# Two-layer convolution and spectral kernel on eight cores: preparation by channel quarters in a ring of five buffers, convolution input by one transfer per shift up to the mixing, constants behind the first quarter

**Trace summary.** One profiled execution on the slowest core, in us unless ns is written; L12 is line 12 of the kernel. 1 busy time (PEld: TensorE's weight loads), 2 busy tenths in 40 slices (PEclk: granted clock), 3 DMA queues, 4 the chain that ended last, 5 costly groups with the idle time before them and its releaser, 6 DMA issues. The chain is left out here.

```text
span 910.7 us, 21076 instructions; the slowest of 8 cores (887.9 to 910.7 us)
## 1 busy us (share of the span) xinstructions
PE 602.2 (66%) x9250; PEld 373.3 (41%) x9250; DVE 394.4 (43%) x756; ACT 329.5 (36%) x425; POOL 257.1 (28%) x430
## 2 busy tenths in 40 slices
PE   0188499459985996774284683567755677567645
PEld 0043454234643372452163462434433444345535
DVE  3748858434853271461421613233322324342217
ACT  0101104684246124763275472134433433334100
POOL 4000002640222023773543634133153314440000
PEclk9998588668675766665598695777877878979778
DMA  9844606941393528634649557999999989988658
GB/s 282 267 112 154 217 1 139 297 132 28 62 297 94 97 43 243 204 116 94 111 141 233 140 174 219 297 262 306 303 298 304 285 270 319 317 276 300 263 121 278
DMA packets 86484, 184.37 MB, mean 202 GB/s; under 512 B 48568, under 2 KB 66744, under 8 KB 77048
## 3 DMA queue, kind: packets, MB, share of 16 engines
q1 hardware_dynamic: 77032, 83.32, 34.6%
q10 hardware_dynamic: 9360, 99.70, 33.6%
HBM read 152.32 MB, written 30.68 MB: 201 GB/s over the span
## 5 line engine op out<-in xcount | busy, mean ns | idle before, releaser
L328 PE MATMUL conv_ps<-xs,ws 128*32 128x256 f32 x2048 | 174.7, 496 | 43.5 <-DMA ident<-in_ident 12.6
L285 ACT COPY xs<-xs 32x2512 f32<-32x2512 f32 x64 | 146.4, 2287 | 71.7 <-POOL xs L261 62.8
L304 DVE COPY xs<-xs 64x2504 f32<-64x2504 f32 x50 | 80.3, 1608 | 208.8 <-ACT xs L285 208.7
L328 PEld LDWEIGHTS conv_ps<-xs,ws 128*32 128x32 f32 x2048 | 75.3, 137 | 130.2 <-issue 74.7
L1460 PE MATMUL m_ps<-xt,xr 128*32 128x64 f32 x4224 | 80.2, 235 | 46.6 <-issue 44.3
L276 POOL TENSOR_TENSOR ws<-bands,ch_mask 128x256 f32<-128x256 f32 x128 | 86.9, 695 | 71.0 <-DMA bands<-band 71.0
L1460 PEld LDWEIGHTS m_ps<-xt,xr 128*32 128x32 f32 x4224 | 72.8, 120 | 59.3 <-issue 57.0
L706 DVE BATCH_NORM_STATS2 stats<-xt 128x6 f32<-128x256 f32 x256 | 84.8, 410 | 24.2 <-DMA xt<-in_x_pix 24.2
L253 POOL COPY xs<-rim 32x144 f32<-32x144 f32 x64 | 26.1, 408 | 239.6 <-DMA xs<-in_x_steps 239.4
L794 DVE STREAM_TRANSPOSE xt<-xt 128x1024 f32<-128x1024 f32 x64 | 73.0, 1206 | 0.0
L923 PE MATMUL z_ps<-xt,kws 32*64 32x512 f32 x1024 | 67.2, 679 | 4.3 <-DVE kws L748 4.3
(11 more groups left out here) (132 smaller groups left out, 675.2 us busy)
## 6 DMA issues: line engine op xcount, KB each, us to landing
xt<-in_wts ACTq DMA_DIRECT2D x31, 2048.0 KB, 12.3
xt<-in_x_pix ACTq DMA_DIRECT2D x11, 2048.0 KB, 14.2
xs<-in_x_steps SPq DMA_DIRECT2D x64, 315.0 KB, 6.2
y_rest<-stage SPq DMA_DIRECT2D x48, 256.0 KB, 5.7
xt<-in_x_pix SPq DMA_DIRECT2D x5, 2048.0 KB, 18.2
bands<-band SPq DMA_DIRECT2D x16, 512.0 KB, 14.0
spec<-xh SPq DMA_DIRECT2D x2, 2112.0 KB, 11.1
y_blk<-stage SPq DMA_DIRECT2D x16, 256.0 KB, 3.3
```

The costliest lines, as they stand in the source:

```text
L285: self.nc.scalar.copy(self.xs[QP:2 * QP, n % XR, :, 0:ERUN - 1], self.xs[0:QP, n % XR, :, 1:ERUN]).then_inc(self.copied, 1)
L304: self.nc.vector.tensor_copy(self.xs[2 * QP:4 * QP, n % XR, :, 0:ERUN - 2], self.xs[0:2 * QP, n % XR, :, 2:ERUN]).then_inc(self.shifted, 1)
L328: ins = self.nc.tensor.matmul(self.ps[n % 2][QP * q:QP * (q + 1), part], lhs, rhs, start=s == 0, stop=s == 1)
```

**Starting point.**

- profiled execution's own time: 912.6 us
- its span (slowest core, core 3): 910.7 us; other cores 887.9 to 903.9 us
- PE busy: 602.2 us, 66% of the span, granted clock 0.769
- DVE / ACT / POOL busy: 394.4 / 329.5 / 257.1 us
- DMA: 184.37 MB, mean 202 GB/s; 300 GB/s at a share of 0.98 from 640 to 680 us
- first mean product of image 0 on PE: 38.69 us
- last convolution product in `prepare`: 422.49 us
- first statistics product of `forward`: 448.97 us
- first product of `mix`: 565.05 us

**Task.**

```python
# x: (16, 512, 64, 64) fp32
# layer 0, on g = group_norm(x, 32 groups)
key = softmax(einsum('bchw,oc->bohw', g, K_w) + K_b, over the 4096 pixels)   # 49 maps
f = einsum('bcn,bnk->bck', g, key).reshape(b, c, 7, 7)
f = einsum('bcij,oc->boij', f, conv0_w) + conv0_b
f = relu((f - mean) / sqrt(var + eps) * ln_w + ln_b)
f = einsum('bcij,oc->boij', f, conv1_w) + conv1_b
x = x + depthwise_conv(g, f, 7x7, pad 3)          # a filter of its own for each image and channel
# layer 1, on v = group_norm(x, 32 groups): 64 channels of either end
x = x + real(ifft2(concat(einsum(fft2(v)[:, :64], w1), 0, einsum(fft2(v)[:, -64:], w2))))
```

**Modification.**

`x_pix` is laid out by quarters of the channels, not of the pixels. A quarter's statistics, its 1/std and its part of the logits follow as soon as that quarter is in; the five buffers form a plain ring (`slot_of`), and a quarter's buffer is free after its own gather, which has products of 128 columns in place of 512. The first load is one quarter, then the constants, then the rest. Filters are ready 38 slots after an image's start (31 for the last), so `prepare` holds 18 convolution steps in place of 24 and `forward` 18 in place of 13. For these 36 steps `xs` is filled by four transfers of 315 KB, one for each shift, and the copies on ACT and DVE are left out; the other 28 keep one transfer and the copies. Rims are set after the shifts, on all partitions. Loads of `xt` carry a limit of 4096 on a piece.

```diff
+PIECE = 4096
...
-PERIOD, SPAN = 16, 26
+PERIOD, SPAN, LAST_SOONER = 16, 38, 7
 START = [PERIOD * _b for _b in range(IMGS)]
 READY = [_s + SPAN for _s in START]
-CONV_AT = (1, 11, 12, 13, 14, 15)
-LAST_CONV_AT = (16, 18, 20, 21, 23, 24, 25)
-SHIFT_FROM = START[-1] + 11
+READY[-1] -= LAST_SOONER
+RIMMED = [_s + PERIOD + 1 for _s in START]
+CONV_AT = (7, 11, 13, 14)
+LAST_CONV_AT = (17, 23, 24, 25, 26, 27, 28, 29, 30, 31)
 
...
-PE_AT = {0: ["mean"], 1: ["var"], 2: ["logits0"], 3: ["logits1"], 4: ["logits2"], 5: ["logits3", "rims", "logit_bias"],
-         7: ["peer_max", "eturn0", "eturn1"], 8: ["gather0", "eturn2"], 9: ["gather1", "eturn3"], 10: ["gather2"],
-         11: ["gather3", "total"], 12: ["taps"], 13: ["conv0"], 17: ["ln_mean"], 19: ["ln_var"], 22: ["conv1"],
-         25: ["bias_fold"]}
...
+PE_AT = {2: ["mean0"], 4: ["var0"], 7: ["mean1"], 8: ["var1", "logits0"], 9: ["mean2"], 10: ["logits1"], 11: ["var2"],
+         12: ["mean3", "logits2"], 13: ["var3"], 15: ["logits3", "logit_bias", "rims"], 17: ["peer_max"],
+         18: ["eturn0", "eturn1", "eturn2", "eturn3", "total"], 19: ["gather0"], 20: ["gather1"], 21: ["gather2"],
+         22: ["gather3"], 23: ["taps"], 24: ["conv0"], 26: ["ln_mean"], 28: ["ln_var"], 32: ["conv1"], 39: ["bias_fold"]}
...
+LAST_AT = {26: 25, 27: 26, 28: 26, 29: 27, 30: 27, 31: 27, 32: 28, 35: 28, 36: 29, 37: 30, 38: 31, 39: 32}
+DENSE_AT = 14
+IMAGE_AT = {START[-1] + 11: 0, START[-1] + 20: 1, START[-1] + 30: 2}
...
-PLACES = [("var", 0), ("rows", 0, 4), ("rows", 0, 11), ("columns", 0, 1), ("columns", 0, 6), ("pair", 1), ("pair", 1), ("mean", 1),
-          ("var", 1), ("rows", 1, 7), ("columns", 1, 2), ("columns", 1, 7), ("after", 1)]
+PLACES = [("pair", 0), ("pair", 0), ("pair", 0), ("mean", 0), ("var", 0), ("rows", 0, 4), ("rows", 0, 11),
+          ("columns", 0, 1), ("columns", 0, 6), ("pair", 1), ("pair", 1), ("pair", 1), ("mean", 1), ("var", 1), ("rows", 1, 7),
+          ("columns", 1, 2), ("columns", 1, 7), ("after", 1)]
 FORWARD_STEPS = len(PLACES)
+WIDE = EARLY + FORWARD_STEPS
...
-        src = self.x_steps[ORDER[n]].rearrange("p (q w) -> p q w", q=PAIRQ)
-        sp.dma_start(self.xs[0:QP, n % XR], src).then_inc(self.xs_in[n % XR], 16)
+        src = self.x_steps[ORDER[n]]
+        for k in range(COPIES if n < WIDE else 1):
+            dst = self.xs[QP * k:QP * (k + 1), n % XR].rearrange("p q w -> p (q w)")
+            sp.dma_start(dst[:, 0:PAIRQ * ERUN - k], src[:, k:]).then_inc(self.xs_in[n % XR], 16)
+
+    def wait_xs(self, eng, n):
+
+        eng.wait_ge(self.xs_in[n % XR], 16 * sum(COPIES if m < WIDE else 1 for m in range(n % XR, n + 1, XR)))
...
-        dve.wait_ge(self.copied, n + 1)
-        self.nc.vector.tensor_copy(self.xs[2 * QP:4 * QP, n % XR, :, 0:ERUN - 2], self.xs[0:2 * QP, n % XR, :, 2:ERUN]
+        dve.wait_ge(self.copied, n - WIDE + 1)
+        self.nc.vector.tensor_copy(self.xs[2 * QP:4 * QP, n % XR, :, 0:ERUN - 3], self.xs[0:2 * QP, n % XR, :, 2:ERUN - 1]
                                    ).then_inc(self.shifted, 1)
 
-    def shift_by_act(self, act, n):
-
-        act.wait_ge(self.copied, n + 1)
-        self.nc.scalar.copy(self.xs[2 * QP:4 * QP, n % XR, :, 0:ERUN - 2], self.xs[0:2 * QP, n % XR, :, 2:ERUN]
-                            ).then_inc(self.shifted, 1)
-
 
 
     def products(self, pe, n, half):
 
         if half == 0:
-            pe.wait_ge(self.shifted, n + 1)
+            pe.wait_ge(self.rimmed, RIM_OPS * (n + 1))
...
+        def slot_of(b, q):
+
+            return (T * b + q) % XSLOTS
+
+        def wait_x(eng, b, q):
+
+            eng.wait_ge(x_in[slot_of(b, q)], 16 * ((T * b + q) // XSLOTS + 1))
+
+        def load_x(eng, b, q):
+
+            eng.dma_start(xt[:, slot_of(b, q)], x_pix[b, q], max_dma_last_dim=PIECE).then_inc(x_in[slot_of(b, q)], 16)
...
-            for slot in range(NCH):
-                load_x(sp, 0, slot)
-            sp.wait_ge(x_in[NCH - 1], 16)
-            load_x(sp, 1, kept_slot(1))
+            load_x(sp, 0, 0)
+            sp.wait_ge(consts_in, NCONST)
+            for q in range(1, T):
+                load_x(sp, 0, q)
+            load_x(sp, 1, 0)
...
+            def next_image(b, q):
+
+                act.wait_ge(pe_step["taps"], T * b + q + 1)
+                b_in, q_in = divmod(T * b + q + XSLOTS, T)
+                if b_in < IMGS:
+                    load_x(act, b_in, q_in)
+                elif b == IMGS - 1 and q:
+                    spectral.load_weights(act, q - 1)
...
+            done = -1
+            for s, n in enumerate(SLOT_STEP):
+                done = done if n is None else n
+                for piece, b in pieces_at(s, POOL_AT, {"band_fill": band_fill}):
                     piece(b)
-
-            schedule(step, {"band_fill": band_fill}, POOL_AT, ("expand", EXPAND_AHEAD, ahead))
+                conv.upto("rim", min(done + XR, known_steps(s, RIMMED)), lambda m: conv.rims(pool, m))
+                conv.upto("expand", min(done + EXPAND_AHEAD, known_steps(s, READY)), lambda m: conv.expand(pool, m))
...
+            def stats_of(b, q, groups):
+
+                wait_x(dve, b, q)
+                for c in groups:
+                    for h in range(2):
+                        done(v.bn_stats(stats[:, q % 2, c, 2 * h:2 * h + 2].rearrange("p e t -> p (e t)"),
+                                        x[:, slot_of(b, q), c, h].rearrange("p i n -> p (i n)")))
+
+            def sum_means(b, q):
+                settle()
+                v.tensor_reduce(msum[:], stats[:, q % 2, :, :, 1], AX.X, ALU.add).then_inc(s_stat, 1)
+
...
             def logits(b, q):
 
-                pe.wait_ge(s_kws, 4 * b + q + 1)
+                pe.wait_ge(s_kws, T * b + q + 1)
                 if b and q == 0:
-                    pe.wait_ge(act_eturn, 4 * b)
+                    pe.wait_ge(act_eturn, T * b)
                     pe.wait_ge(act_norm, b)
-                first = b % 2
-                for c in range(CG // 4 * q, CG // 4 * (q + 1)):
+                for c in range(QCG):
                     for a in range(4):
                         part = slice(QTR * a, QTR * (a + 1))
                         for h in range(2):
-                            rhs = x[part, first:first + NCH, :, h, c, :].rearrange("p s i n -> p (s i) n")
-                            ins = mm(z_ps[TK * h:TK * h + TK, a], kws[part, c, :], rhs, start=c == 0, stop=c == CG - 1)
-                if q == 3:
-                    ins.then_inc(pe_step["logits"], 1)
...
             def eturn(b, r):
 
                 pe.wait_ge(act_exp, b + 1)
-                if r >= 2:
-                    pe.wait_ge(act_eturn, 4 * b + r - 1)
-                at = CHUNK * (visits(b)[r] - b % 2)
+                if r == 3:
+                    pe.wait_ge(act_eturn, T * b + 1)
                 for k in range(CHUNK):
-                    ins = nc.tensor.transpose(eturn_ps[r % 2][:, P * k:P * (k + 1)], z[:, at + k, :], ident[:])
+                    ins = nc.tensor.transpose(eturn_ps[r % 3][:, P * k:P * (k + 1)], z[:, CHUNK * r + k, :], ident[:])
                 ins.then_inc(pe_step["eturn"], 1)
 
-            def gather(b, r):
-
-                pe.wait_ge(act_eturn, 4 * b + r + 1)
-                for k in range(CHUNK):
-                    pe.wait_ge(s_turn, TURNS * b + CHUNK * r + k + 1)
+            def gather(b, q):
+
+                pe.wait_ge(act_eturn, T * (b + 1))
+                pe.wait_ge(s_turn, TURNS * b + QCG * (q + 1))
+                for k in range(TURNS):
                     for h in range(2):
-                        ins = mm(taps_ps[TK * h:TK * h + TK, :], e_t[:, r % 2, P * k + TK * h:P * k + TK * (h + 1)],
-                                 x[:, visits(b)[r], k, h].rearrange("p c n -> p (c n)"),
-                                 start=r == 0 and k == 0, stop=r == 3 and k == CHUNK - 1)
-                    ins.then_inc(pe_step["taps"], 1)
+                        ins = mm(taps_ps[TK * h:TK * h + TK, P * q:P * (q + 1)], z[:, k, TK * h:TK * (h + 1)],
+                                 x[:, slot_of(b, q), :, h, k, :], start=k == 0, stop=k == TURNS - 1)
+                ins.then_inc(pe_step["taps"], 1)
```

More of the change, by code:

```diff
@@ L97, in order_steps @@
     order, slots, group = [], [], None
-    for s in range(READY[-1] + 1):
+    for s in range(READY[-1] + 2):
         free = s - START[-1] in LAST_CONV_AT if s >= START[-1] + PERIOD else s % PERIOD in CONV_AT
@@ L125 @@
[L125 to L130, removed]
@@ L198, in __init__ @@
         self.next = {name: 0 for name in ("load", "bands", "rim", "expand", "copy", "shift")}
+        self.next["copy"] = self.next["shift"] = WIDE
     def upto(self, name, last, step):
@@ L342, in __init__ @@
         self.wts, self.y_blk = wts, y_blk
-        self.weights = [shared[:, slot] for slot in (1, 2, 4, 0, 3)]
-        self.img = [shared[:, slot].rearrange("p (c w) -> p c w", w=W) for slot in (0, 3)]
+        self.weights = [shared[:, slot] for slot in (3, 4, 0, 1, 2)]
```

(151 more changed lines are left out.)

248 lines of the change are left out of this document (111 added, 137 removed).

**Effect.** New time over old: 1.066, so slower.

The changed kernel takes 967.85 us (median of 4 runs, 965.57 to 971.29), the kernel before beside it 917.24 us. The ratio is 1.066, 95% interval 1.059 to 1.073: slower by 6.6%. It compares fast runs alone, 906.37 and 910.14 us of the kernel before, whose other two (924.34 and 925.56 us) fell in the chip's slower state. The ratios of the experiments are to the kernel before as it ran beside each of them.

The account below looks back on a forecast made before the run. The preparation's beat was taken as set by PE and the chain between two images. Gains of 30 us in periods, 16 at the start and 7 in the tail, less 10 for transfers, gave 924 - 43 = 881 us, range 850 to 915.

Parts of the forecast that it names:

- the added transfers: Forward part: 17 MB more for 18 steps, 57 us at 300 GB/s, fills the queues nearly whole; charged at 10 us.
- half of the idle time: Preparation, each of two full periods: 8 us of PE's 16 us idle time goes, as logits run during the load.
- two steps: Preparation: two convolution steps of 3.64 us each leave every period, 7 us.
- 16 us at the start: Preparation: the first and second images' logits overlap their loads, 8 us each.
- The last image's tail: End of the preparation: about two convolution steps fewer, 7 us gained.
- The five steps moved to the forward part: Forward part: 18 us of PE work given back, mostly into the 40.0 us PE waits there for statistics.
- The gather: Preparation: keeps its columns, in smaller products, at no cost.
- The mixing: Last stretch of the kernel: bound by its weights, shifts earlier unchanged.
- The base: Whole kernel before the change: 924 us, from which the net gain of 43 us was taken.
- The strongest way to the other side: 34 MB of added transfers and many short DVE and PE steps delay quarters and weights; mixing starts later: 945 us.

**Why the prediction was wrong.**

The forecast was 881 us and faster; measured were 967.85 us, a ratio of 1.066 (1.059 to 1.073) to the kernel before. The main cause is the three added input transfers for each of 36 convolution steps. With only the first of the four transfers made (the other 96 partitions of the input then hold zeros or old values) and every instruction of the engines left in, the changed kernel took 886.25 us, ratio 0.973 (0.965 to 0.981): the added transfers cost 0.093, some 85 us. With the result kept, engine copies in place of the added transfers and POOL setting rims two steps ahead and not four, it took 927.45 us, ratio 1.018 (1.009 to 1.027).

- **The added transfers were 57 us of queue time in the forward part, charged at 10 us.** This is the step that failed most: the added transfers were put at 10 us, and measured some 85. The bytes were right (34.9 MB more in all, 34 forecast), their price was not. The queue that carries them was busy for 34.6% of 910.7 us, 315 us, before and for 48.9% of 966.4 us, 473 us, after: 158 us more for 34.9 MB, 221 GB/s, where I had divided by the 300 GB/s that the mixing reached. And they were charged as if only a full queue costs. Between the last gather and the mixing the DMA share rose from 0.61 to 0.88, PE's work stayed at 122 to 124 us and its clock at 0.71, but the stretch went from 212 to 273 us, because PE takes convolution steps in program order and stood 138 us in front of them (27 us before). With one transfer a step the stretch took 204 us, at a clock of 0.77. In this kernel the share that was still free did not show what the transfers would cost.
- **In each of two periods (the time from one image to the next) half of the idle time and two steps were to go, 15 us, and 16 us at the start.** No gain came. Image 3's first gather started 90.1 us after image 2's, against 92.0 us before. With one transfer a step and no copies, the new order had a period of 80.0 us and the old one, with its two steps more, 81.5 us; the whole kernels took 886.25 us (0.973) and 870.13 us (0.963, interval 0.955 to 0.971). The logits did overlap the loads, but PE met new waits of about 9 and 10 us in a period, for the bias and the band of an earlier image: SP's longest wait for a band store was 24.6 us (7.2 before), when it was issued together with the next image's loads. With one transfer a step that wait was 29.2 us in the new order, with four in the old order 7.0 us, so it comes with the order and not with the added transfers. That the loads hold the store up is read from the trace and was not tried. At the start the first gather came at 76.2 us and not 71.6: three of the four quarters now wait for the constants, and the statistics of the second one began at 28.0 us, where the second piece's had begun at 19.4 us.
- **The last image's tail was to lose two steps, 7 us.** Not gained: from the last gather's end to the first statistics product of the forward part it took 128 us, 96 before, and 99 with one transfer a step.
- **The five steps moved to the forward part were to fill the 40 us that PE waits there for statistics.** Those waits did go, from 41 us to under 1 us. But PE stood in front of convolution products instead, as above.
- **The removed copies got no credit.** In the old order, leaving out the copies of ACT and DVE up to the mixing without adding a transfer took the kernel to 0.963 (the rims are set in another form there too). So the chain POOL, ACT, DVE in front of PE was worth about 0.037, some 34 us; the added transfers then cost 0.055 (925.80 us, 1.018, with the whole result), more than the copies had.
- **The gather was to keep its columns, in smaller products, at no cost.** This held: the second image's products took 14.4 us, 15.7 before.
- **The mixing was to shift unchanged.** Nearly: from its first product to the end it took 350.0 us, 345.6 before.
- **The base.** The 43 us were taken off a median of 924 us, while the runs that the ratio goes by lie at 908 us.
- **The strongest way to the other side** was named as added transfers that delay quarters and weights, 945 us, with a chance of 0.10 for slower. That the transfers were the danger was seen, but what they delayed was the convolution input itself, and the chance was far too small.

With four transfers a step the new order is slower than the old one, 1.066 to 1.018, while with one they lie at 0.973 and 0.963. Two things are behind the 0.048. One is how far ahead POOL sets the rims, the border values of a step's input. The changed kernel goes four steps ahead in the preparation, the old order two, and it stood 42 us for a transfer, which SP issued only 29 us into that wait, while the step that PE waited for needed only its bands widened. With rims two ahead the kernel took 943.24 us, ratio 1.046 (1.031 to 1.061). Little of that came from the 42 us: the stretch from the last gather to the mixing still took 269 us (273), and half of the gain lies ahead of it, where a period fell from 90.1 to 79.9 us. The other is that the new order has four steps in a period where the old has six and puts five more in the forward part. From 165 to 330 us the DMA share was 0.88 in the old order with four transfers and 0.66 in the changed kernel, but then the changed kernel had 60.8 MB to move up to the mixing, against 54.6 MB, at the same 223 to 228 GB/s; by estimate 27 us. With copies in place of added transfers in the forward part alone it took 936.58 us, ratio 1.029. With rims two ahead in both orders, the added transfers in place of copies cost 0.028 in the new order (1.046 and 1.018) and 0.018 in the old; that they cost more in the new one is then within the intervals.

The Trainium skill, page "DMA: Bandwidth & Descriptors", section "Rules for kernel authors", says that two transfers to disjoint partition halves do not run side by side, since both go over all 16 DMA engines, and asks for one transfer over 128 partitions. By that rule four transfers of 32 partitions take about four times as long as one, an estimate from that section. The traces agree in direction: from 150 to 330 us the transfers of one step landed 3.8, 4.9, 6.0 and 6.9 us after their issue, where the single one before took 4.0 us, and between the last gather and the mixing the three added ones took 12.5, 13.3 and 14.6 us, where the single one before took 3.9 us. The second figure is not the rule's alone, since other loads ran beside them. That a single transfer over 128 partitions would do better was not tried.

What stays open: whether the bytes or the number of the added transfers cost more; whether the new order costs a little by itself (0.973 against 0.963, intervals that overlap); how much of the 85 us is the clock, which was 0.77 in the middle stretch with one transfer a step and 0.71 in the changed kernel (PE was busy 6 us less); and what the limit of 4096 on a piece does, which every kernel in the new order had.

**What to carry to other kernels.**

Before engine copies are replaced by transfers, measure both ends: the kernel with neither (here 0.963) shows what the copies hold up, the kernel with the transfers what they cost in turn. Price a transfer by the wait of the engine that takes its data in program order, at the rate that the same stretch shows in the trace (here 223 to 228 GB/s, not the 300 of the mixing), not by the free share of the queues. An engine that prepares several steps ahead should wait for nothing that a nearer step doesn't need. And when a removed wait is followed by a faster kernel, compare the stretch that held it before calling it the cause: here most of the gain lay elsewhere.

**What the runs showed of the hardware.**

- Issuing is not always short. In the changed kernel SP needed 24.3 us to issue two band stores of 34 KB at 337 us, at a DMA share of 0.84; in the kernel before the same pair took 2.5 us at 334 us, at a share of 0.06. The two of 256 KB took 8.9 us at 150 us (share 0.82) and 1.5 us at 241 us (0.34). So the issue was long where the DMA engines were busy, and the next issue on SP came only after it.
- With the limit of 4096 on a piece, the queue of ACT, which carries most image pieces and the weights, went from 9360 to 25488 packets for the same 99.7 MB. The queue's busy time stayed at 306 to 308 us (33.6% of 910.7, 31.9% of 966.4).
- With four input transfers a step the stretch between the last gather and the mixing ran at 223, 227 and 228 GB/s in three kernels, at DMA shares of 0.88 to 0.91, while the mixing reached 300 GB/s at 0.98.
